# An attention stage with steps buffered four deep, three mask slots, and more small work on GpSimd

## The chip, the cores and the metric

The kernel runs on one core of a Trainium2 chip. The metric is the device time of one execution in microseconds (us), from the first to the last instruction and what lies around them; a lower time is better. Of the core, five engines matter here: TensorE (PE) multiplies matrices, VectorE (DVE) and GpSimd (POOL) do elementwise work in SBUF, ScalarE (ACT) applies functions with a scale and a bias, and SyncE (SP) issues the transfers. DVE and ACT also reach PSUM, where PE leaves its sums.

## What is computed

Four graph layers over 4096 nodes of 256 features follow each other. Layers 0 to 2 are not touched by the change. Layer 3, cut to what matters:

```python
Wh = jnp.einsum('nd,hdo->nho', x, W)                 # 4 heads of 64 features
s_i = jnp.einsum('nho,ho->nh', Wh, a[:, :fo, 0])
s_j = jnp.einsum('nho,ho->nh', Wh, a[:, fo:, 0])
e = leaky_relu(s_i[:, None, :] + s_j[None, :, :], 0.2)
attention = softmax(where(adj_with_diagonal != 0, e, -inf), axis=1)
h_prime = jnp.einsum('ijh,jho->iho', attention, Wh)
x = layernorm(x + h_prime.reshape(n, h * fo))
```

## The kernel before

The change lies in `stage_attend`, the last stage, which computes layer 3. The exponential of the leaky ReLU splits: where s_i + s_j is positive it is a product of a row factor and a column factor, and where it is negative a product of two others. So the stage needs two 0/1-like masks per head, one of the edges with a positive sum (`m_pos`) and one of the edges with a negative sum (`m_neg`), and two sets of column values (`V`): Wh times the column factor `ep` or `en`. PE multiplies masks (fp8 bytes) by values.

**Tiling.** The 4096 rows i are cut into 4 blocks of 1024 (`IB`), and each block runs through the 4 heads: 16 passes, numbered n = 0 to 15 and called heads 0 to 15 below. The 4096 columns j are 32 tiles of 128, in 8 quads of four (`QJ`), k = 0 to 7. g = 8n + k counts quads. For each quad:

- ACT makes the `step` of each of the four tiles (line 1267): the sign of s_i + s_j for 1024 rows, as bytes, from the row scores `s_bc` (spread over all partitions) and the tile's own score. From head 3 on, the step of the fourth tile of quads 1, 4 and 7 (`OWN`) is made by GpSimd instead (line 1221).
- DVE makes four `m_pos` (line 1314), each step AND pattern AND adjacency mask, and one `m_neg` over the whole quad (line 1318), and signals `neg_ready`.
- PE runs 64 matmuls of 128x130 (lines 1458 and 1460), eight row tiles by four column tiles by two masks, and adds to PSUM.

`step` holds two quads, so ACT may begin quad g only when `neg_ready` says that quad g - 2 is used. The masks hold four quads (`SLOTS`), so DVE may begin quad g when PE has finished quad g - 4.

**The end of a head.** After the masks of quad 0 of the next head, DVE takes the sums out of PSUM in four parts (`leave`, lines 1329 and 1331), each when PE has finished it; PE may write a part of the next head only when it is out. After the masks of quad 1 DVE scales and joins the two halves and adds them to x (`join`, lines 1338 to 1351). At the first head of a new block, DVE takes the statistics of the block before after quad 2 (lines 1359 and 1362) and normalises it after quad 6 (line 1379).

**Values.** The values of head 0 are made before the first head, in four units of 8 tiles. Those of heads 1, 2 and 3 are made one head ahead, in two units of 16 tiles each. A unit has three steps: `values` on DVE multiplies Wh (`WhX`) by `en` and by `ep` into the buffer `v2`, two instructions of 128x1040 (line 1281, after the masks of quads 2 and 5); `values_hi` on ACT copies each half to 16 bits (line 1235, after the steps of quads 3 and 6); `values_lo` on DVE makes the remainders (line 1290, after the masks of quads 4 and 7). `v2` has room for one such unit. The counters are `v2_ready`, `hi_done` and `low_done`.

The order on each engine is the order of the code; each engine runs its list in that order and waits on semaphores.

Of the kernel before, what the change touches and what calls it, by code (L numbers as in the profile page):

```python
# [35 lines left out]
P = 128  # L36
# [8 lines left out]
H = 4  # L45
# [14 lines left out]
IB = 1024  # L60
IT = IB // P
QJ = 4
SLOTS = 4
JOINS = 5
XW = D + 2 * H
KB = 1024
# [1029 lines left out]
def stage_attend(net, x_old, out, s_rows):  # L1096
# [15 lines left out]
    step = net.take("step", [P, 2, IB // RB, QJ, RB], I8)  # L1112
# [36 lines left out]
    first_unit = {0: 0, 1: 4, 2: 6, 3: 8}  # L1149

    with ExitStack() as ctx:  # L1151
        (x_in, step_ready, own_step, pos_ready, neg_ready, pe_done, part_done, left, joined, chain, sd_ready, normed,
         o_out, lift_ready, top_done, top_turned, rows_turned, rows_ready, rows_out, small, exps, v2_ready,
         hi_done, low_done) = sems(
            ctx, nc, "t", "x step own pos neg pe part left joined chain sd normed oout lift top ttop rturn rows "
                          "rout small exp v2 hi low")
        blk = ctx.enter_context(nc.Block())
        x_src = x_old.rearrange("(b t p) f -> b p t f", t=IT, p=P)
# [9 lines left out]
        def on_gpsimd(n, k, j):  # L1168

            return n >= H - 1 and j == QJ - 1 and k in OWN  # L1170

        def own_steps(g):

            return sum(on_gpsimd(i // nq, i % nq, QJ - 1) for i in range(g))

        def store(sp, b):
            for half in range(2):
                t = slice(half * IT // 2, (half + 1) * IT // 2)
                sp.wait_ge(normed, b * IT + t.stop)
# [28 lines left out]
        @blk.gpsimd  # L1208
        def _(pool):
            pool.memset(lifts[:, 0:1], LIFT_POS).then_inc(lift_ready, 1)  # L1210
            pool.memset(lifts[:, 1:2], LIFT_NEG).then_inc(lift_ready, 1)
            pool.memset(lifts[:, 2:3], LIFT_POS - LIFT_NEG).then_inc(lift_ready, 1)
            pool.wait_ge(small, 7)
            for n, (b, h) in enumerate(heads):
                for k in range(nq):
                    g = n * nq + k
                    if on_gpsimd(n, k, QJ - 1):
                        jt = k * QJ + QJ - 1
                        pool.wait_ge(s_in[h % 2], (n // 2 + 1) * 16)
                        pool.wait_ge(neg_ready, g - 1)  # L1220
                        pool.tensor_scalar(step[:, g % 2, :, QJ - 1], strips(s_bc[:, h % 2]),
                                           net.s_less[:, jt:jt + 1, h], -1.0, ALU.is_gt, ALU.mult)\
                            .then_inc(own_step, 1)

        def v2_tiles(i):
            h, a, z, at = units[i]
            return v2[:, :, at:at + z - a]

        @blk.scalar
        def _(act):  # L1230
            def values_hi(i):
                h, a, z, at = units[i]
                for pn in (1, 0):
                    act.wait_ge(v2_ready, 2 * i + 2 - pn)
                    act.activation(V[:, h, a:z, pn, 0], v2_tiles(i)[:, pn], ACT.Copy, scale=1.0 / LOW)\
                        .then_inc(hi_done, 1)

            def deviation(b):
                act.wait_ge(chain, b * NORM + 2 * IT)
# [12 lines left out]
            act.activation(net.ab[:, :, :, 0], t0[:], ACT.Exp, scale=1.0 - SLOPE).then_inc(exps, 1)  # L1252
            act.activation(net.ab[:, :, :, 1], t1[:], ACT.Exp, bias=lifts[:, 2:3], scale=SLOPE - 1.0).then_inc(exps, 1)
            for n, (b, h) in enumerate(heads):
                act.wait_ge(s_in[h % 2], (n // 2 + 1) * 16)
                for k in range(nq):
                    g = n * nq + k
                    if h == 0 and b and k == NORM_AT:
                        deviation(b - 1)
                    if g == 0:  # L1260
                        act.wait_ge(small, 7)
                    if g > 1:
                        act.wait_ge(neg_ready, g - 1)
                    for j in range(QJ):
                        jt = k * QJ + j
                        if not on_gpsimd(n, k, j):
                            last = act.activation(step[:, g % 2, :, j], strips(s_bc[:, h % 2]), ACT.Sign,  # L1267
                                                  bias=net.s_less[:, jt:jt + 1, h], scale=-1.0)
                    last.then_inc(step_ready, 1)
                    if n < H - 1 and k in (3, 6):  # L1270
                        values_hi(first_unit[n + 1] + k // 6)
            deviation(nib - 1)

        @blk.vector
        def _(dve):
# [17 lines left out]
            def masks(n, b, h, k):  # L1293
# [7 lines left out]
                if h == 0:  # L1301
                    dve.wait_ge(m_in[k], 16 * (b + 1))
                if on_gpsimd(n, k, QJ - 1):
                    dve.wait_ge(own_step, own_steps(g + 1))
                dve.wait_ge(step_ready, g + 1)
                if g >= SLOTS:
# [5 lines left out]
                for j in range(QJ):  # L1312
                    jt = k * QJ + j
                    last = dve.scalar_tensor_tensor(  # L1314
                        m_pos[:, slot, :, j].bitcast(U32), step[:, g % 2, :, j].bitcast(U32),
                        net.pat[:, jt, h].bitcast(U32), M[:, k, :, j].bitcast(U32), ALU.bitwise_and, ALU.bitwise_and)
                last.then_inc(pos_ready, 1)
                dve.scalar_tensor_tensor(  # L1318
                    words(m_neg[:, slot]), words(step[:, g % 2]), net.full[:].bitcast(U32), words(M[:, k]),
                    ALU.bitwise_xor, ALU.bitwise_and).then_inc(neg_ready, 1)  # L1320

            def leave(n):
# [106 lines left out]
            for n, (b, h) in enumerate(heads):  # L1429
                for k in range(nq):  # L1430
                    masks(n, b, h, k)
                    if n < H - 1:
# [110 lines left out]
```

## Time and profile before

| | before |
|---|---|
| median of three runs | 2476.11 us (2473.55 to 2477.37) |
| the profiled execution, its own time | 2475.14 us |
| its span, first to last instruction | 2473.3 us |
| PE busy in the span | 2289.0 us (93%) |
| DVE busy | 1837.7 us (74%) |
| ACT busy | 971.0 us (39%) |
| POOL busy | 218.4 us (9%) |

The shares are means over stages with different limits, so the stage itself has to be read: it begins its quads at 1856 us and PE ends at 2457 us. A matmul's end is modelled and matmuls overlap, so PE's progress is best read from the time of many of them, or from the starts. The granted clock is given as a share of 2.4 GHz; 0.5 is the lower level, 1.2 GHz.

### The profile page before, as it was taken

The numbers are of one execution on the slowest core, as the hardware profiler recorded it, in microseconds if no ns is written. First come the engines' busy times: TensorE is split into PE (matmuls) and PEld (weight loads), VectorE is DVE, ScalarE is ACT, GpSimd is POOL, SyncE is SP. The second block draws the span as 40 slices with busy tenths as digits, with TensorE's granted clock in tenths as the row PEclk, the third lists the DMA queues.
The fourth block names the chain that finished last, engine by engine and source line by source line (L and its number), as shares of the span: only waits on it lengthen the run. The fifth ranks groups of instructions, "written<-read, shape, count | busy, mean of one in ns | idle before, by whom it ended". The sixth has DMA issues, their size and how long they took to land. (4 is left out here: it accounts for less than half of the span.)

```text
span 2473.3 us, 50255 instructions
## 1 busy us (share of the span) xinstructions
PE 2289.0 (93%) x18445; PEld 2031.6 (82%) x18445; DVE 1837.7 (74%) x3874; ACT 971.0 (39%) x1078; POOL 218.4 (9%) x102
## 2 busy tenths in 40 slices
PE   8999997999999999999999999799966788879886
PEld 7888886888888888887888888688856778879886
DVE  5888886466666666667666666788867888898888
ACT  4444442100000000002455554100018888879885
POOL 0000001000000000000011111000000033333332
PEclk9999998999999999999999999899988999999998
DMA  6787884000000000001666665233340031211200
GB/s 182 252 259 243 251 261 148 10 18 10 9 17 9 18 9 23 29 0 61 200 192 198 198 189 159 73 100 102 91 149 10 10 104 36 79 52 53 76 21 18
DMA packets 240703, 242.42 MB, mean 98 GB/s; under 512 B 11878, under 2 KB 238504, under 8 KB 240552
## 3 DMA queue, kind: packets, MB, share of 16 engines
q1 hardware_dynamic: 240552, 240.47, 31.3%
q8 instruction: 87, 1.43, 0.2%
q14 instruction: 64, 0.52, 0.1%
HBM read 206.80 MB, written 33.62 MB: 97 GB/s over the span
## 5 line engine op out<-in xcount | busy, mean ns | idle before, releaser
L838 PE MATMUL ps<-S,hi 128*128 128x512 f32 x1984 | 703.2, 397 | 9.5 <-DVE lo L603 9.5
L999 DVE SCALAR_TENSOR_TENSOR acc<-ps,node,acc 128x256 f32<-128x256 f32 x1024 | 444.4, 479 | 238.3 <-PE ps L1064 208.6
L1458 PE MATMUL ps<-V,m_pos 128*128 128x130 f16 x4096 | 496.9, 222 | 114.4 <-DVE m_neg L1318 104.8
L840 PE MATMUL ps<-S,lo 128*128 128x256 f32 x2048 | 570.3, 281 | 0.0
L1267 ACT ACTIVATE step<-s_bc,s_less 128x1024 int8<-128x1024 f32 x473 | 497.8, 1135 | 72.4 <-DVE m_neg L1318 72.3
L1458 PEld LDWEIGHTS ps<-V,m_pos 128*128 128x128 fp8e5 x4096 | 405.9, 99 | 124.8 <-DVE m_neg L1318 121.5
L1460 PE MATMUL ps<-V,m_neg 128*128 128x130 f16 x4096 | 496.5, 223 | 0.0
L838 PEld LDWEIGHTS ps<-S,hi 128*128 128x128 f32 x1984 | 373.7, 188 | 93.9 <-issue 5.9
L1460 PEld LDWEIGHTS ps<-V,m_neg 128*128 128x128 fp8e5 x4096 | 402.0, 98 | 0.0
L1064 PE MATMUL ps<-w2hi,HT_lo 128*128 128x512 f32 x1024 | 398.4, 389 | 0.0
L1064 PE MATMUL ps<-w2lo,HT_hi 128*128 128x512 f32 x1024 | 398.4, 389 | 0.0
L1064 PE MATMUL ps<-w2hi,HT_hi 128*128 128x512 f32 x1024 | 398.3, 389 | 0.0
L840 PEld LDWEIGHTS ps<-S,lo 128*128 128x128 f32 x2048 | 388.8, 190 | 2.9
L603 DVE TENSOR_TENSOR lo<-raw,hi 128x1024 fp32r<-128x1024 f32 x256 | 311.7, 1222 | 89.5 <-ACT hi L497 87.2
L497 ACT ACTIVATE hi<-raw 128x1024 fp32r<-128x1024 f32 x256 | 268.7, 1056 | 193.8 <-PE ps L840 186.0
L1314 DVE SCALAR_TENSOR_TENSOR m_pos<-step,pat,M 128x256 uint32<-128x256 uint32 x512 | 222.3, 496 | 76.6 <-ACT step L1267 45.0
L966 ACT ACTIVATE w2hi<-w2raw 128x1024 fp32r<-128x1024 f32 x16 | 17.0, 1064 | 595.5 <-PE ps L1064 594.9
L847 PE MATMUL ps<-V,scaled_mask 128*128 128x257 f16 x2048 | 236.7, 276 | 2.1 <-DVE scaled_mask L608 2.1
L847 PEld LDWEIGHTS ps<-V,scaled_mask 128*128 128x128 bf16 x2048 | 200.2, 98 | 32.3 <-DVE scaled_mask L608 2.2
L1064 PEld LDWEIGHTS ps<-w2lo,HT_hi 128*128 128x128 f32 x1024 | 192.2, 188 | 39.9
L1064 PEld LDWEIGHTS ps<-w2hi,HT_hi 128*128 128x128 f32 x1024 | 192.2, 188 | 39.9
L1064 PEld LDWEIGHTS ps<-w2hi,HT_lo 128*128 128x128 f32 x1024 | 192.2, 188 | 39.9
(161 smaller groups left out, 1848.3 us busy)
## 6 DMA issues: line engine op xcount, KB each, us to landing
raw<-in_adj_t SPq DMA_DIRECT2D x256, 512.0 KB, 4.4
mask<-m SPq DMA_DIRECT2D x128, 128.0 KB, 3.0
raw<-mask SPq DMA_DIRECT2D x128, 128.0 KB, 2.0
M<-mask SPq DMA_DIRECT2D x32, 512.0 KB, 4.4
x<-xn SPq DMA_DIRECT2D x48, 256.0 KB, 5.3
w2raw<-in_w SPq DMA_DIRECT2D x32, 256.0 KB, 2.9
xr<-x SPq DMA_DIRECT2D x32, 256.0 KB, 3.9
s_bc<-s_rows SPq DMA_DIRECT2D x16, 512.0 KB, 3.7
```

The lines of the kernel that those rows point to most:

```text
L497: act.activation(hi[:, k % RING], raw[:, k % RING], ACT.Copy).then_inc(hi_ready, 1)
L603: dve.tensor_tensor(lo[:, k % RING], raw[:, k % RING], hi[:, k % RING].bitcast(F32), ALU.subtract).then_inc(lo_ready, 1)
L838: pe.matmul(ps[:, bank, :], hi[:, k % RING, j, part], S[:, jt, :], start=go, stop=False)
L840: last = pe.matmul(ps[:, bank, 0:D], lo[:, k % RING, j, part], S[:, jt, 0:D], start=False, stop=False)
L847: last = pe.matmul(ps[:, bank, 0:D + 1], lo[:, k % RING, j, part], V[:, jt, q], start=go and q == 0, stop=end and q == 1)
L966: act.activation(whi[:, par].rearrange("p c (k f) -> p c k f", k=2), raw[:, par], ACT.Copy)\
L999: dve.scalar_tensor_tensor(acc[:, n], ps[:, n % 8, k * D:(k + 1) * D], node[:, n, ds(2 * q + k, 1)], acc[:, n], ALU.mult, ALU.add).then_in ...
L1064: last = pe.matmul(ps[:, n % 8, :], a[:, c, cols], w[:, par, c], start=(m == 0), stop=(m == 5))
L1267: last = act.activation(step[:, g % 2, :, j], strips(s_bc[:, h % 2]), ACT.Sign, bias=net.s_less[:, jt:jt + 1, h], scale=-1.0)
L1314: last = dve.scalar_tensor_tensor(m_pos[:, slot, :, j].bitcast(U32), step[:, g % 2, :, j].bitcast(U32), net.pat[:, jt, h].bitcast(U32), M[ ...
L1458: pe.matmul(ps[:, t, 0:W2], m_pos[:, slot, t // 2, j, part].bitcast(F8), V[:, h, jt, 0].rearrange("p q f -> p (q f)"), start=go, stop=stop)
L1460: return pe.matmul(ps[:, t, W2:2 * W2], m_neg[:, slot, t // 2, j, part].bitcast(F8), V[:, h, jt, 1].rearrange("p q f -> p (q f)"), start=F ...
```

## The change

1. `step` holds four quads instead of two (`AHEAD`): ACT, and GpSimd for its steps, may begin quad g when quad g - 4 is used. The masks hold three quads instead of four. Together they take as much SBUF as before.
2. The `values` multiplications of heads 1 to 3 move from DVE to GpSimd, one instruction per tile of 128x65: 32 per unit, 192 in all, in a list that stands before GpSimd's steps. A unit begins when `low_done` says that DVE has made the low halves of all units before it. `values_hi` and `values_lo` come after quads 3 and 7 instead of 3 and 6, and 4 and 7.
3. From head 3 on, GpSimd makes the fourth step of quads 1, 3, 5 and 7: 52 steps instead of 39.
4. In heads 0 to 2, DVE makes the fourth step of quads 1 and 6 (`EARLY`), right before the masks of that quad.

```diff
-SLOTS = 4
+SLOTS = 3
+AHEAD = 4
...
-    OWN = (1, 4, 7)
+    OWN = (1, 3, 5, 7)
+    EARLY = (1, 6)
...
+            for i in range(first_unit[1], len(units)):
+                h, a, z, at = units[i]
+                pool.wait_ge(low_done, 2 * i)
+                for pn, e in ((1, en), (0, ep)):
+                    for jt in range(a, z):
+                        last = pool.tensor_scalar(v2_tiles(i)[:, pn, jt - a], WhX[:, jt, h], e[:, jt, h:h + 1], LOW,
+                                                  ALU.mult, ALU.mult)
+                    last.then_inc(v2_ready, 1)
...
-                        pool.wait_ge(neg_ready, g - 1)
-                        pool.tensor_scalar(step[:, g % 2, :, QJ - 1], strips(s_bc[:, h % 2]),
+                        pool.wait_ge(neg_ready, g + 1 - AHEAD)
+                        pool.tensor_scalar(step[:, g % AHEAD, :, QJ - 1], strips(s_bc[:, h % 2]),
...
-                    if g > 1:
-                        act.wait_ge(neg_ready, g - 1)
+                    if g >= AHEAD:
+                        act.wait_ge(neg_ready, g + 1 - AHEAD)
...
-                    if n < H - 1 and k in (3, 6):
-                        values_hi(first_unit[n + 1] + k // 6)
+                    if n < H - 1 and k in (3, 7):
+                        values_hi(first_unit[n + 1] + k // 7)
...
+                if on_vector(n, k, QJ - 1):
+                    jt = k * QJ + QJ - 1
+                    dve.wait_ge(s_in[h % 2], (n // 2 + 1) * 16)
+                    at_least(dve, neg_ready, g + 1 - AHEAD)
+                    dve.tensor_scalar(step[:, g % AHEAD, :, QJ - 1], strips(s_bc[:, h % 2]), net.s_less[:, jt:jt + 1, h],
+                                      -1.0, ALU.is_gt, ALU.mult).then_inc(own_step, 1)
...
-                        if k in (2, 5):
-                            values(first_unit[n + 1] + k // 5)
-                        if k in (4, 7):
-                            values_lo(first_unit[n + 1] + k // 7)
+                    if n < H - 1 and k in (3, 7):
+                        values_lo(first_unit[n + 1] + k // 7)
```

On DVE, the middle of head 1 before, from the masks of quad 2 (`m_pos`, `m_neg`) on; `v_99` is the buffer v2:

```order
L1314 SCALAR_TENSOR_TENSOR m_pos_9457<-step_9456,pat_60,M_65 128x4x64 x4
L1318 SCALAR_TENSOR_TENSOR m_neg_9458<-step_9456,full_61,M_65 128x1024
L1281 SCALAR_TENSOR_TENSOR v_99_9459<-WhX_7833,en_9474 128x1040
L1281 SCALAR_TENSOR_TENSOR v_99_9459<-WhX_7833,ep_9473 128x1040
L1314 SCALAR_TENSOR_TENSOR m_pos_9457<-step_9456,pat_60,M_65 128x4x64 x4
L1318 SCALAR_TENSOR_TENSOR m_neg_9458<-step_9456,full_61,M_65 128x1024
L1314 SCALAR_TENSOR_TENSOR m_pos_9457<-step_9456,pat_60,M_65 128x4x64 x4
L1318 SCALAR_TENSOR_TENSOR m_neg_9458<-step_9456,full_61,M_65 128x1024
L1290 SCALAR_TENSOR_TENSOR V_9455<-V_9455,v_99_9459 128x16x65 x2
```

The same place after, from the masks of quad 3 to those of quad 6:

```order
L1340 SCALAR_TENSOR_TENSOR m_pos_9457<-step_9456,pat_60,M_65 128x4x64 x4
L1344 SCALAR_TENSOR_TENSOR m_neg_9458<-step_9456,full_61,M_65 128x1024
L1309 SCALAR_TENSOR_TENSOR V_9455<-V_9455,v_99_9459 128x16x65 x2
L1340 SCALAR_TENSOR_TENSOR m_pos_9457<-step_9456,pat_60,M_65 128x4x64 x4
L1344 SCALAR_TENSOR_TENSOR m_neg_9458<-step_9456,full_61,M_65 128x1024
L1340 SCALAR_TENSOR_TENSOR m_pos_9457<-step_9456,pat_60,M_65 128x4x64 x4
L1344 SCALAR_TENSOR_TENSOR m_neg_9458<-step_9456,full_61,M_65 128x1024
L1328 TENSOR_SCALAR step_9456<-s_bc_66,s_less_59 128x4x256
L1340 SCALAR_TENSOR_TENSOR m_pos_9457<-step_9456,pat_60,M_65 128x4x64 x4
```

The two multiplications into v2 are gone from DVE, the low halves (V) come one quad earlier, and a step of DVE's own stands before the masks of quad 6.

On POOL, the end of its list before, from its last small settings of the start (`lifts`) on, and after:

```order
L1210 MEMSET lifts_9481 128x1
L1211 MEMSET lifts_9481 128x1
L1212 MEMSET lifts_9481 128x1
L1221 TENSOR_SCALAR step_9456<-s_bc_66,s_less_59 128x4x256 x39
L1151 UNCONDITIONAL_BRANCH
```

```order
L1226 MEMSET lifts_9481 128x1
L1234 TENSOR_SCALAR v_99_9459<-WhX_7833,en_9474 128x65 x16
L1234 TENSOR_SCALAR v_99_9459<-WhX_7833,ep_9473 128x65 x16
L1234 TENSOR_SCALAR v_99_9459<-WhX_7833,en_9474 128x65 x16
L1234 TENSOR_SCALAR v_99_9459<-WhX_7833,ep_9473 128x65 x16
...
L1244 TENSOR_SCALAR step_9456<-s_bc_66,s_less_59 128x4x256 x52
```

The six units of 32 small multiplications (two of the six are shown) stand ahead of all of POOL's steps, and there are 13 steps more.

## Rows read from the trace of the kernel before

**Rows 1.** Windows, heads 0, 1, 2, then 3 to 15: length, engines' busy time, PEclk

```profile
1863.40:1903.90 40.50, 32.63 (x514) 31.61 (x515) 32.78 (x51) 39.48 (x39) 0.00 (x0) 0.96 0.04 15
1903.90:1947.40 43.50, 32.65 (x513) 31.44 (x514) 38.11 (x62) 37.65 (x37) 0.00 (x0) 0.96 0.04 14
1947.40:1991.60 44.20, 32.64 (x513) 31.44 (x514) 38.88 (x62) 36.96 (x36) 5.98 (x1) 0.96 0.10 37
1991.60:2457.40 465.80, 402.51 (x6656) 395.58 (x6656) 405.58 (x775) 390.65 (x374) 152.22 (x38) 0.98 0.17 53
```

**Rows 2.** Waits in heads 3 to 15: who for whom, total us, times, longest

```profile
ACT step L1267 <- DVE m_neg L1318: 69.3, 43, 2.8
PE ps L1458 <- DVE m_neg L1318: 60.7, 35, 2.6
...
PE ps L1458 <- DVE u L1331: 5.4, 6, 2.8
```

**Rows 3.** Timeline of PE in head 10, first matmuls of quads 1 and 2

```profile
2250.58 0.23 PE L1458 MATMUL ps<-V,m_pos 128*128 128x130 f16 x1 [0.49 <-DVE m_neg L1318]
...
2256.95 0.23 PE L1458 MATMUL ps<-V,m_pos 128*128 128x130 f16 x1 [2.45 <-DVE m_neg L1318]
```

**Rows 4.** Timeline of DVE in head 8: u parts, masks, join, masks, statistics

```profile
2170.14 0.42 DVE L1329 TENSOR_SCALAR u<-ps 128x260 f32<-128x260 f32 x1
...
2173.33 1.66 DVE L1314 SCALAR_TENSOR_TENSOR m_pos<-step,pat,M 128x256 uint32<-128x256 uint32 x4
...
2176.11 1.23 DVE L1338 TENSOR_TENSOR u<-u,ab 128x1040 f32<-128x1040 f32 x1
...
2179.68 1.67 DVE L1314 SCALAR_TENSOR_TENSOR m_pos<-step,pat,M 128x256 uint32<-128x256 uint32 x4
...
2182.46 2.71 DVE L1359 BATCH_NORM_STATS2 stats<-x_odd 128x6 f32<-128x256 f32 x8
...
2185.77 1.64 DVE L1314 SCALAR_TENSOR_TENSOR m_pos<-step,pat,M 128x256 uint32<-128x256 uint32 x4
```

**Rows 5.** Windows of PE alone, one quad each: length, busy, PEclk, DMA

```profile
2250.65:2254.30 3.65, 3.65 (x64) 1.00 0.00 0
...
2222.50:2227.50 5.00, 5.00 (x64) 0.71 0.01 3
```

**Rows 6.** Steps on POOL: all 39 (ns least, median, most), two in the timeline, DVE beside

```profile
L1221 POOL TENSOR_SCALAR step<-s_bc,s_less x39: 3701/3702/6182, 1985.0 to 2445.8; 128x1024 int8<-128x1024 f32 x39
...
2206.85 6.18 POOL L1221 TENSOR_SCALAR step<-s_bc,s_less 128x1024 int8<-128x1024 f32 x1 [7.11 <-DVE m_neg L1318]
...
2256.81 2.45 DVE L1314 SCALAR_TENSOR_TENSOR m_pos<-step,pat,M 128x256 uint32<-128x256 uint32 x4
...
2257.06 4.11 POOL L1221 TENSOR_SCALAR step<-s_bc,s_less 128x1024 int8<-128x1024 f32 x1 [12.73 <-DVE m_neg L1318]
```

**Rows 7.** Timeline: other POOL work in an earlier stage, beside DVE and alone

```profile
1214.53 1.23 DVE L603 TENSOR_TENSOR lo<-raw,hi 128x1024 fp32r<-128x1024 f32 x1
...
1214.74 1.92 POOL L477 TENSOR_TENSOR v<-h,rr 128x512 f32<-128x512 f32 x1 [7.50 <-ACT rr L534]
...
1553.52 1.04 POOL L477 TENSOR_TENSOR v<-h,rr 128x512 f32<-128x512 f32 x1 [8.59 <-ACT rr L534]
1554.50 0.19 POOL L478 COPY v<-rr 128x2 f32<-128x2 f32 x1
```

**Rows 8.** Timeline of ACT in head 0: 16 steps, two copies of values

```profile
1856.13 16.72 ACT L1267 ACTIVATE step<-s_bc,s_less 128x1024 int8<-128x1024 f32 x16
1872.85 2.24 ACT L1235 ACTIVATE V<-v 128x1040 f16<-128x1040 f32 x2
```

**Rows 9.** Timeline of DVE in head 0: a multiplication of values, two low halves

```profile
1871.59 1.23 DVE L1281 SCALAR_TENSOR_TENSOR v<-WhX,en 128x1040 f32<-128x1040 f32 x1
...
1882.11 2.38 DVE L1290 SCALAR_TENSOR_TENSOR V<-V,v 128x1040 f16<-128x1040 f16 x2
```

**Rows 10.** DVE's lines by form: a conversion of the same size, us in all, mean ns

```profile
L614 DVE TENSOR_SCALAR m<-raw 128x1024 uint8<-128x1024 f32 x128 | 88.0, 687 | 7.9 <-DMA mask<-m 7.9
```

More of the change, by code:

```diff
@@ L1111, in stage_attend @@
     net.start(net.AT_MASK + net.size(M.shape, U8))
-    step = net.take("step", [P, 2, IB // RB, QJ, RB], I8)
+    step = net.take("step", [P, AHEAD, IB // RB, QJ, RB], I8)
     m_pos = net.take("m_pos", [P, SLOTS, IB // RB, QJ, RB], U8)
@@ L1151, in stage_attend @@
     with ExitStack() as ctx:
-        (x_in, step_ready, own_step, pos_ready, neg_ready, pe_done, part_done, left, joined, chain, sd_ready, normed,
+        (x_in, step_ready, pool_step, own_step, pos_ready, neg_ready, pe_done, part_done, left, joined, chain, sd_ready, normed,
          o_out, lift_ready, top_done, top_turned, rows_turned, rows_ready, rows_out, small, exps, v2_ready,
          hi_done, low_done) = sems(
-            ctx, nc, "t", "x step own pos neg pe part left joined chain sd normed oout lift top ttop rturn rows "
+            ctx, nc, "t", "x step pool own pos neg pe part left joined chain sd normed oout lift top ttop rturn rows "
                           "rout small exp v2 hi low")
@@ L1170, in on_gpsimd, with on_vector, pool_steps @@
             return n >= H - 1 and j == QJ - 1 and k in OWN
+        def on_vector(n, k, j):
+            return n < H - 1 and j == QJ - 1 and k in EARLY
         def own_steps(g):
+            return sum(on_vector(i // nq, i % nq, QJ - 1) for i in range(g))
+        def pool_steps(g):
             return sum(on_gpsimd(i // nq, i % nq, QJ - 1) for i in range(g))
@@ L1213, in _ @@
             pool.wait_ge(small, 7)
+            pool.wait_ge(exps, 2)
+            for i in range(first_unit[1], len(units)):
+                h, a, z, at = units[i]
+                pool.wait_ge(low_done, 2 * i)
[4 more added lines that the diff above has]
+                    last.then_inc(v2_ready, 1)
             for n, (b, h) in enumerate(heads):
@@ L1219, in _ @@
                         pool.wait_ge(s_in[h % 2], (n // 2 + 1) * 16)
-                        pool.wait_ge(neg_ready, g - 1)
-                        pool.tensor_scalar(step[:, g % 2, :, QJ - 1], strips(s_bc[:, h % 2]),
+                        pool.wait_ge(neg_ready, g + 1 - AHEAD)
+                        pool.tensor_scalar(step[:, g % AHEAD, :, QJ - 1], strips(s_bc[:, h % 2]),
                                            net.s_less[:, jt:jt + 1, h], -1.0, ALU.is_gt, ALU.mult)\
[L1223 to L1227, printed above, removed]
+                            .then_inc(pool_step, 1)
         @blk.scalar
@@ L1261, in _ @@
                         act.wait_ge(small, 7)
-                    if g > 1:
-                        act.wait_ge(neg_ready, g - 1)
+                    if g >= AHEAD:
+                        act.wait_ge(neg_ready, g + 1 - AHEAD)
                     for j in range(QJ):
                         jt = k * QJ + j
-                        if not on_gpsimd(n, k, j):
-                            last = act.activation(step[:, g % 2, :, j], strips(s_bc[:, h % 2]), ACT.Sign,
+                        if not on_gpsimd(n, k, j) and not on_vector(n, k, j):
+                            last = act.activation(step[:, g % AHEAD, :, j], strips(s_bc[:, h % 2]), ACT.Sign,
                                                   bias=net.s_less[:, jt:jt + 1, h], scale=-1.0)
                     last.then_inc(step_ready, 1)
-                    if n < H - 1 and k in (3, 6):
-                        values_hi(first_unit[n + 1] + k // 6)
+                    if n < H - 1 and k in (3, 7):
+                        values_hi(first_unit[n + 1] + k // 7)
             deviation(nib - 1)
@@ L1314, in masks @@
                     last = dve.scalar_tensor_tensor(
-                        m_pos[:, slot, :, j].bitcast(U32), step[:, g % 2, :, j].bitcast(U32),
+                        m_pos[:, slot, :, j].bitcast(U32), step[:, g % AHEAD, :, j].bitcast(U32),
                         net.pat[:, jt, h].bitcast(U32), M[:, k, :, j].bitcast(U32), ALU.bitwise_and, ALU.bitwise_and)
@@ L1318, in masks @@
                 dve.scalar_tensor_tensor(
-                    words(m_neg[:, slot]), words(step[:, g % 2]), net.full[:].bitcast(U32), words(M[:, k]),
+                    words(m_neg[:, slot]), words(step[:, g % AHEAD]), net.full[:].bitcast(U32), words(M[:, k]),
                     ALU.bitwise_xor, ALU.bitwise_and).then_inc(neg_ready, 1)
```

4 lines of the change are left out of this document (3 added, 1 removed).

## The prediction

> **What bounds the kernel now.** I read the table of windows first, then the waits, then the timelines of three engines. The change touches only the attention stage, 1863 to 2457 us of the span. Heads are numbered n = 0 to 15 (four blocks of four heads); k = 0 to 7 is the quad inside a head. The first three heads take 40.5, 43.5 and 44.2 us, the other thirteen 465.8 us together, 35.8 each [rows 1]. One quad of matmuls is 64 instructions in 3.65 us at full clock [rows 5], 3.73 with the step to the next quad, so a head can't be shorter than 8 x 3.73 = 29.9 us. What lies above that is TensorE (PE) waiting. In heads 3 to 15 PE waits 60.7 us for m_neg and 5.4 us for u, 66.1 in all; ScalarE (ACT) waits 69.3 us for VectorE (DVE), because only two steps fit in its buffer [rows 2]. That last wait is the one the change aims at, but ACT's wait is not PE's. In head 10, where DVE comes in time, PE still waits 0.49 us before quad 1 and 2.45 us before quad 2 [rows 3], 2.9 in all. Its cause is DVE's own order: after a head's end come four parts of u (3.2 us), a quad of masks (2.78), the join (3.6), and masks again [rows 4]; no step is late there. So 2.9 us of waiting per head stay, whatever the buffers are. Of the 66.1 us, 13 x 2.9 = 38 are of that kind and 28 can be had at most by earlier steps.
>
> **Steps four deep, fourth step of quads 1, 3, 5, 7 on GpSimd (heads 3 to 15).** ACT makes 28 instead of 29 steps per head at 16.72 / 16 = 1.045 us [rows 8]: 29.3 us, under DVE's load of 8 x 2.78 + 3.2 + 3.6 = 29.0 plus what GpSimd costs it and plus the statistics. With four buffers ACT works through DVE's 6.8 us of u and join, so I take ACT's lateness as gone. What is late next is DVE. Three mask slots instead of four cost nothing in my working: DVE makes a quad in 2.78 us and PE uses one in 3.73, but the row of u parts stops DVE after quad 0 of the next head anyway, so it never gets three ahead there.
>
> What is new is the port. A step on GpSimd (POOL) takes 3.70 us when DVE doesn't use two SBUF inputs, 4.11 or 6.18 when it does, and the four m_pos beside one take 2.45 us instead of 1.66 [rows 4, 6]: DVE loses 0.79 us. In the old order most of them began while DVE waited for ACT. Now the step of quad 5 is released by m_neg of quad 1 (the slot count, g + 1 - 4), exactly when DVE begins the join, and that is on the path to quad 2: +0.79 us in each head. The steps of quads 1, 3 and 7 are released inside stretches where DVE is ahead of PE (after quads 5, 7 and 3) and I cost them at nothing there; the cover is DVE's 3.73 - 2.78 = 0.95 us per quad, and if it is gone each costs 0.79.
>
> The port itself shows in an earlier stage: a POOL multiply begun 0.21 us after a two-input DVE one takes 1.92 us, and 1.04 alone [rows 7], so POOL waits for DVE's instruction to end. The other way round DVE waits only 0.79 us for a step of 3.70. The Trainium skill (SBUF — State Buffer, "Who interferes with whom") says that such two instructions contend and that the second one "fully blocks" until the first finishes. The trace agrees with it for POOL and not for DVE; by the rule as written, a hit would cost DVE about 3.7 us instead of 0.79.
>
> Sum of PE's waiting in heads 3 to 15 after. Seven plain heads (n = 3, 6, 7, 10, 11, 14, 15): 2.9 + 0.79 = 3.7. Three heads with statistics after quad 2 (n = 4, 8, 12): the eight statistics and their sums take 3.3 us [rows 4], then 2.87 us for the masks, against one PE quad of 3.73: 2.3 more, and about 0.6 from steps that meet DVE while it catches up: 6.6. The heads behind those (n = 5, 9, 13), which DVE enters late because of the norm: 4.5. Together 25.9 + 19.8 + 13.5 = 59.2, against 66.1: -6.9 us. Then the clock. The granted clock of these heads is 0.98 on average [rows 1], some 19 us at 1.2 GHz, and one such stretch makes 64 matmuls in 5.00 instead of 3.65 us [rows 5], after the 2.5 us wait of quad 2. The waits before quad 2 grow to 3.2 us, so I expect one more such stretch than now: +1.4. **Term: -5.5 us.** Bounds: if no POOL step holds DVE, 7 x 2.9 + 3 x 5.2 + 3 x 3.5 = 46.4, -19.7, and with half of the slow stretches gone -23; if every step hits, PE's waits add up to 66 again, and four more slow stretches make it +5.
>
> **Values on GpSimd (heads 0 to 2).** DVE loses two multiplications of 1.23 us per unit [rows 9], 2.3 us in sequence, two units per head: 4.6 us less. It gains two steps per head (quads 1 and 6). No such step ran on DVE; the nearest rows are a conversion of the same size (0.69 us [rows 10]) and a 128x1040 two-input multiply (1.23 us [rows 9]); I take 0.8, nearer to the first since it too has one tensor input, so 1.6 per head. ACT makes 30 steps and four copies, 31.4 + 4.3 = 35.6 us [rows 8]. By these engines alone a head would take 36 to 37 us. But the values form a chain of their own: one buffer v2 serves all units, so POOL may begin unit i + 1 only when DVE has made the low half of unit i, then multiplies 32 tiles (time T), ACT copies the second half (1.1), DVE makes the low half (1.2). From POOL's end at quad 7 to its end one head later: ACT's copy and first quad of steps 1.2 + 4.2, DVE's masks of quads 0 to 3 11.1, u parts 3.2, join 3.6, step 0.8 and low halves 2.3, all in order, then a whole T for the second unit: about 27.4 + T with handovers. (The other unit of the head is multiplied beside this, with 19 us to do so.) At 43.5 and 44.2 us now, the change gains in these heads only if T is under 16.5.
>
> T is 32 small instructions of 128x65. Per element POOL takes 1.04 / 512 = 2.0 ns in a multiply and 3.70 / 1024 = 3.6 ns in a step [rows 6, 7], and a copy of two elements takes 0.19 us [rows 7]: between 0.13 and 0.42 us each. I take 0.3: 9.6 us alone. Beside them DVE makes four quads of masks, 12 us of two-input instructions without a pause, 21 of them. A POOL instruction waits for the end of the one that runs; of the meetings in the trace it mostly entered at the second boundary (4.11), in three cases at the fifth (6.18). If one enters at each boundary, 21 are done in 12 us and 11 follow in 3.3: T = 15.3. If one enters at every second, T = 18.5; if hardly any, 12 + 9.6 = 22. I take 15.3, since a small read should fit between two DVE instructions: heads 1 and 2 take 42.7, -0.8 and -1.5; head 0, where only one unit lies on the chain, -1.2. **Term: -3.5 us**, between -16 (T = 10) and +16 (T = 22).
>
> **Sum.** The profiled execution took 2475.1 us, its span 2473.3; it is 1.0 under the median of the three runs, 2476.1. 2475.1 - 5.5 - 3.5 = 2466.1; for a median run 2467.
>
> **Rivals.**
> - *The port hardly bites.* POOL's small reads slip between DVE's, and the steps meet single-input work. T = 11 gives heads of 38.4 (-5, -6, and -3 in head 0), the later heads -23: 37 us less, **2439**. For it: the median of the 39 old steps is 3.70 us [rows 6]. Against: those began while DVE waited, which the deeper buffer ends. Chance 0.20.
> - *POOL starves behind the masks, slower.* In heads 0 to 2 POOL finds no gap while DVE works, T = 22, and DVE stands idle before the low half of each second unit: heads of 49.4, +16 with head 0, less 5.5 later: **2487**. It decides against the change from T = 18.3 on. For it: the 6.18 us step lost five boundaries in a row. Against: u parts and ACT's waits leave gaps. Chance 0.18.
> - *Nothing comes of it.* All four steps per head hit DVE on the path and PE falls to 1.2 GHz more often: the later heads give 0, the first -3: **2473**. For it: DVE's slack per quad (0.95) hardly exceeds one hit (0.79). Chance 0.20.
> - *A step holds DVE for all of its 3.70 us.* The hit in the join is then 3.7 instead of 0.8: 13 x 2.9 = 38 more, **2505**. Against: 2.45 - 1.66 = 0.79 us in every hit of the trace [rows 4, 6]. Chance 0.02. (This is what the page named above states.)
>
> **How the numbers follow.** The forecast has 0.40. A change of 0.2%, 5 us, is what a measurement of this kernel can tell. Faster: 0.85 of the forecast, the first rival and a little of the third, 0.56. Same: 0.25. Slower: most of the second, all of the fourth, 0.19. The range reaches into the first rival and to the second: 2443 to 2486; it leaves a tenth out on each side.
>
> **What would show it.** Right: in heads 3 to 15 ACT's wait for m_neg stays but DVE no longer waits for steps; PE's wait before quad 2 is 3.2 rather than 2.45 us; one instruction of the join is longer by 0.8. In heads 0 to 2 POOL's 32 tiles of a second unit take 15 us, of which DVE waits 3 or so before the low half. Wrong: tiles of 0.6 us or more each, or steps of POOL that always last 3.70 us; a DVE step of over 1.3 us; PE at half clock in most heads; or a wait on a mask slot, which would say that three are too few.

## The result, and the profile after

The changed kernel takes **2489.41 us** (median, 2486.67 to 2490.2) against 2476.11: a ratio of 1.0053 with a 95% interval of 1.004 to 1.0067, slower by 13 us. The forecast was 2467 (2443 to 2486), faster. The profiled execution took 2488.6 us, its span is 2486.8.

Windows of heads 0, 1, 2 and 3 to 15 in the changed kernel, the view of [rows 1] (length, busy time of PE, PEld, DVE, ACT, POOL, then PEclk):

```profile
1863.90:1905.20 41.30, 33.28 (x512) 32.63 (x512) 31.53 (x49) 35.77 (x35) 29.05 (x58) 0.87 0.05 14
1905.20:1952.00 46.80, 34.21 (x512) 33.84 (x512) 36.63 (x60) 35.38 (x35) 34.60 (x65) 0.83 0.04 13
1952.00:1998.80 46.80, 33.44 (x512) 32.94 (x513) 36.71 (x60) 35.41 (x35) 36.27 (x55) 0.86 0.11 35
1998.80:2471.00 472.20, 418.45 (x6656) 412.56 (x6656) 428.39 (x775) 375.93 (x361) 266.06 (x50) 0.94 0.16 52
```

Against [rows 1] heads 0 to 2 take 134.9 instead of 128.2 us (+6.7), heads 3 to 15 472.2 instead of 465.8 (+6.4). In the latter PE stands idle less than before, 472.20 - 418.45 = 53.8 us instead of 465.80 - 402.51 = 63.3. But its busy time, for the same 6656 matmuls, is 15.9 us longer, and the clock is 0.94 instead of 0.98. That is the part of the forecast that failed there.

The waits in heads 3 to 15 (who for whom: us, times, longest), then in heads 0 to 2:

```profile
POOL step L1244 <- DVE m_neg L1344: 192.7, 45, 8.6
...
ACT step L1286 <- DVE m_neg L1344: 59.2, 24, 4.0
PE ps L1481 <- DVE m_neg L1344: 52.9, 22, 3.3
...
DVE m_pos L1340 <- PE ps L1483: 12.8, 17, 1.2
PE ps L1481 <- DVE u L1357: 10.4, 3, 9.8
```

```profile
ACT V L1254 <- POOL v L1234: 28.3, 5, 7.0
...
PE ps L1481 <- DVE u L1357: 17.9, 2, 9.9
```

In heads 0 to 2 ACT waits 28.3 us for GpSimd's values, and PE 8 to 10 us at the start of heads 1, 2 and 3 (2 to 3 in the kernel before). PE is also busy 3.0 us longer there, at a lower clock (0.83 to 0.87 instead of 0.96). In the later heads DVE now meets the mask slots (12.8 us, never over 1.2 at once).

The join of head 9 in DVE's timeline (start, us), beside quad 1 of head 10, which answers to [rows 4]; then PE's first matmuls of quads 1 and 2 of head 10, which answer to [rows 3]:

```profile
2258.70 1.23 DVE L1364 TENSOR_TENSOR u<-u,ab 128x1040 f32<-128x1040 f32 x1
2259.96 1.50 DVE L1367 TENSOR_TENSOR u<-u 128x520 f32<-128x520 f32 x1
2261.49 0.20 DVE L1369 RECIPROCAL rd<-u 128x8 f32<-128x8 f32 x1
```

```profile
2258.83 0.23 PE L1481 MATMUL ps<-V,m_pos 128*128 128x130 f16 x1
...
2265.98 0.29 PE L1481 MATMUL ps<-V,m_pos 128*128 128x130 f16 x1 [3.24 <-DVE m_neg L1344]
```

The addition in the join (L1367) takes 1.50 us, and so it does in each of heads 3 to 15; without a step of GpSimd beside it, it takes 0.70. The wait before quad 2 has grown from 2.45 to 3.24. (Counted from the start of the last matmul to the start of the next, less one step, it is 2.6 before and 3.4 after; counts below are made in this way.)

GpSimd's value tiles in all (ns least, median, most), and a stretch of head 1 (start, us, x how many):

```profile
L1234 POOL TENSOR_SCALAR v<-WhX,en x96: 321/324/1519, 1855.4 to 1979.7; 128x65 f32<-128x65 f32 x96
L1234 POOL TENSOR_SCALAR v<-WhX,ep x96: 321/383/2254, 1862.0 to 1989.4; 128x65 f32<-128x65 f32 x96
```

```profile
1931.56 1.82 POOL L1234 TENSOR_SCALAR v<-WhX,en 128x65 f32<-128x65 f32 x4
...
1937.14 2.25 POOL L1234 TENSOR_SCALAR v<-WhX,ep 128x65 f32<-128x65 f32 x1
...
1939.46 3.49 POOL L1234 TENSOR_SCALAR v<-WhX,ep 128x65 f32<-128x65 f32 x9
```

DVE beside them:

```profile
1931.34 1.86 DVE L1340 SCALAR_TENSOR_TENSOR m_pos<-step,pat,M 128x256 uint32<-128x256 uint32 x4
...
1936.80 1.33 DVE L1344 SCALAR_TENSOR_TENSOR m_neg<-step,full,M 128x1024 uint32<-128x1024 uint32 x1
1938.05 1.23 DVE L1309 SCALAR_TENSOR_TENSOR V<-V,v 128x1040 f16<-128x1040 f16 x1
```

Alone, nine tiles take 3.49 us, one every 0.39. Beside four m_pos one tile gets in at each boundary (four in 1.82). The tile that met m_neg and the low half behind it took 2.25. A unit of 32 tiles takes 19.5 to 19.7 us from the third unit on.

### The profile page after: what moved, and what is told of

The parts are those of the page before. It is cut to its first block and busy times, and to the rows that moved or that the text cites. A ratio compares the mean times of both kernels' runs of the same rounds, so it can differ in the third digit from the quotient of the medians.

```text
span 2486.8 us, 50452 instructions
## 1 busy us (share of the span) xinstructions
PE 2307.5 (93%) x18445; PEld 2053.0 (83%) x18445; DVE 1855.7 (75%) x3868; ACT 949.7 (38%) x1059; POOL 433.3 (17%) x307
## 5 line engine op out<-in xcount | busy, mean ns | idle before, releaser
L1481 PE MATMUL ps<-V,m_pos 128*128 128x130 f16 x4096 | 516.9, 227 | 108.9 <-DVE m_neg L1344 80.3
L1483 PE MATMUL ps<-V,m_neg 128*128 128x130 f16 x4096 | 516.5, 228 | 0.0
L1481 PEld LDWEIGHTS ps<-V,m_pos 128*128 128x128 fp8e5 x4096 | 417.9, 102 | 116.2 <-DVE m_neg L1344 115.1
L1286 ACT ACTIVATE step<-s_bc,s_less 128x1024 int8<-128x1024 f32 x454 | 476.3, 1137 | 59.2 <-DVE m_neg L1344 59.2
L1483 PEld LDWEIGHTS ps<-V,m_neg 128*128 128x128 fp8e5 x4096 | 413.8, 101 | 0.0
L1244 POOL TENSOR_SCALAR step<-s_bc,s_less 128x1024 int8<-128x1024 f32 x52 | 273.5, 5261 | 192.8 <-DVE m_neg L1344 192.7
L1340 DVE SCALAR_TENSOR_TENSOR m_pos<-step,pat,M 128x256 uint32<-128x256 uint32 x512 | 230.4, 511 | 42.9 <-ACT step L1286 22.3
```

The costliest lines, as they stand in the source:

```text
L1244: pool.tensor_scalar(step[:, g % AHEAD, :, QJ - 1], strips(s_bc[:, h % 2]), net.s_less[:, jt:jt + 1, h], -1.0, ALU.is_gt, ALU.mult)\
L1286: last = act.activation(step[:, g % AHEAD, :, j], strips(s_bc[:, h % 2]), ACT.Sign, bias=net.s_less[:, jt:jt + 1, h], scale=-1.0)
L1340: last = dve.scalar_tensor_tensor(m_pos[:, slot, :, j].bitcast(U32), step[:, g % AHEAD, :, j].bitcast(U32), net.pat[:, jt, h].bitcast(U32) ...
L1481: pe.matmul(ps[:, t, 0:W2], m_pos[:, slot, t // 2, j, part].bitcast(F8), V[:, h, jt, 0].rearrange("p q f -> p (q f)"), start=go, stop=stop)
L1483: return pe.matmul(ps[:, t, W2:2 * W2], m_neg[:, slot, t // 2, j, part].bitcast(F8), V[:, h, jt, 1].rearrange("p q f -> p (q f)"), start=F ...
```

## The experiments

One table holds what is read below: the median of the runs, the ratio to the kernel before, timed beside it, with its interval, the length of heads 0 to 2, and for heads 3 to 15 length, PE's busy time and the rest (idle), from the windows, and the quads at half clock. Such a quad is one that lasts over 3.92 us from the start of its first to the start of its last matmul; the others take 3.67 to 3.69 in the kernel before and in the changed one.

| kernel | us | ratio | heads 0-2 | heads 3-15 | busy | idle | half-clock quads |
|---|---|---|---|---|---|---|---|
| before | 2476.1 | | 128 | 465.8 | 402.5 | 63.3 | 5 |
| changed | 2489.4 | 1.0053 | 135 | 472.2 | 418.5 | 53.8 | 14 |
| values on VectorE | 2481.5 | 1.0018 (1.0008 to 1.0028) | 129 | 472.6 | 419.3 | 53.3 | 14 |
| half the tiles | 2469.9 | 0.9976 (0.9966 to 0.9985) | 116 | 472.3 | 421.5 | 50.8 | 15 |
| step at quad 4 | 2477.6 | 1.0004 (0.9994 to 1.0013) | 135 | 461.4 | 411.5 | 49.9 | 11 |
| depth alone | 2464.6 | 0.9957 (0.994 to 0.9974) | 127 | 456.3 | 410.9 | 45.4 | 11 |
| longer join | 2488.7 | 1.0051 (1.0034 to 1.0068) | 130 | 477.7 | 413.8 | 63.9 | 12 |
| before, shifted | 2478.1 | 1.0005 (0.9996 to 1.0015) | 130 | 467.4 | 414.1 | 53.3 | 13 |
| changed, shifted | 2490.4 | 1.0057 (1.004 to 1.0074) | 138 | 472.4 | 417.2 | 55.2 | 13 |
| depth, later copies | 2451.5 | 0.9905 (0.9889 to 0.9922) | 116 | 454.3 | 406.1 | 48.2 | 8 |
| depth, one own step | 2457.3 | 0.9927 (0.9911 to 0.9944) | 127 | 448.8 | 410.7 | 38.1 | 11 |
| both of these | 2444.7 | 0.9877 (0.986 to 0.9893) | 115 | 448.5 | 410.3 | 38.2 | 11 |
| and the join later | 2414.2 | 0.975 (0.9734 to 0.9766) | 115 | 419.1 | 397.4 | 21.7 | 3 |
| and two own steps | 2409.1 | 0.9729 (0.9713 to 0.9746) | 115 | 412.5 | 397.1 | 15.4 | 3 |

### Heads 0 to 2: is it the values on GpSimd?

**Values on VectorE**: the changed kernel, with the multiplications and the copies where they stood before.

```diff
-            for i in range(first_unit[1], len(units)):
-                ...pool.tensor_scalar(v2_tiles(i)...)
+                        if k in (2, 5):
+                            values(first_unit[n + 1] + k // 5)
```

> The changed kernel with one part undone: the values of heads 1 to 3 are multiplied on VectorE again, at their old places (after quads 2 and 5, copies after 3 and 6, low halves after 4 and 7). Everything else stays as changed. Theory (the chain of 32 small GpSimd multiplications, T = 19.6 us, sets the length of heads 0 to 2): these heads fall from 134.9 us to 116-122 us in sum, since VectorE's own load (39.9 us a head with its two steps) sets them; heads 3 to 15 stay at 472 us; the whole 2472-2478 us. Rival (the deeper buffers or VectorE's own steps made heads 0 to 2 longer, not the tiles): they stay above 130 us and the whole at 2485-2491 us.

Heads 0 to 2 fall by 6.2 us, to 128.7, about what they were before, and not to the 116 to 122 that I expected; the later heads stay as they are, and the whole, 2481.5, lies between the two ranges. So GpSimd's values cost 6.2 of the 6.7 us. Depth alone (below) has 127.4 us here: the deeper buffer gains 0.8, and VectorE's own steps cost 1.3.

**Half the tiles**: only every second tile is multiplied.

```diff
-                    for jt in range(a, z):
+                    for jt in range(a, z, 2):
```

> The changed kernel in which GpSimd multiplies only every second tile of the values (16 of 32 instructions per unit); the other half of the values of heads 1 to 3 is left out. Theory: a head in this stage lasts 27.4 us plus the time T of the second unit on GpSimd; T falls from 19.6 to 9 to 10, other limits take over, heads 0 to 2 fall from 134.9 us to 115 to 121, and the whole to 2470 to 2476. Rival: the order of the work on VectorE (its own steps, the places of the low halves) is what is late; then heads 0 to 2 stay at 130 or more and the whole at 2485 or more.

Heads 0 to 2 fall to 116 us and the whole to 2469.9, as the theory has it, though T does not: the second unit of a head takes 13.6, not 9 to 10. In the timeline of head 1 (POOL; both halves of that unit):

```profile
1916.87 7.29 POOL L1234 TENSOR_SCALAR v<-WhX,en 128x65 f32<-128x65 f32 x8 [13.06 <-DVE V L1309]
1924.26 6.24 POOL L1234 TENSOR_SCALAR v<-WhX,ep 128x65 f32<-128x65 f32 x8
```

All 16 fall beside DVE's work, at 0.85 us each. The prediction's formula, 27.4 + T, gives 41.0 for heads that took 40.6 and 40.1, and 47.0 with T = 19.6 for heads of 46.8.

**Depth, later copies**: the kernel before with four steps and three mask slots (depth alone, below), and the copies of values later.

```diff
-                    if n < H - 1 and k in (3, 6):
-                        values_hi(first_unit[n + 1] + k // 6)
+                    if n < H - 1 and k in (5, 7):
+                        values_hi(first_unit[n + 1] + k // 7)
...
+                        if k in (5, 7):
+                            values_lo(first_unit[n + 1] + k // 7)
                         if k in (2, 5):
                             values(first_unit[n + 1] + k // 5)
-                        if k in (4, 7):
-                            values_lo(first_unit[n + 1] + k // 7)
```

> The kernel before with four steps buffered and three mask slots (as in e3), and in heads 0 to 2 ScalarE's copies after quads 5 and 7 and the low halves after quads 5 and 7, so that VectorE has made the values well before ScalarE comes to copy them. Theory: with four steps buffered ScalarE runs ahead of VectorE and then stands before its copy until VectorE has made the values, so it loses what it was ahead; with the copies later, heads 0 to 2 fall from e3's 127.4 us to 116 to 121 and the whole to 2454 to 2459. Rival: something else (VectorE's own work of 38 us per head, PE's sums) sets these heads; then 125 or more, and 2462 to 2467 as in e3.

Heads 0 to 2 fall from 127 to 116 us, and the whole, 2451.5, is 2.5 us under the theory's range. ACT's wait for the values, in heads 0 to 2 of depth alone, then here:

```profile
ACT V L1236 <- DVE v L1282: 12.5, 5, 5.0
```

```profile
ACT V L1236 <- DVE v L1282: 0.5, 1, 0.5
```

The kernel before has 9.2 us of this wait in these heads. What ACT gained by two more step slots it lost again before its copy, and the depth gave next to nothing there until the copies moved.

### Heads 3 to 15: waits or clock?

**Depth alone**: the kernel before, and of the change only this.

```diff
-SLOTS = 4
+SLOTS = 3
+AHEAD = 4
```

> The kernel before with the buffers alone changed: steps four deep, masks three; values on VectorE and GpSimd's steps at quads 1, 4 and 7 as before. Theory (depth takes away the lateness of ScalarE; the losses come from the tiles in heads 0 to 2 and from the step of quad 5 in the join): heads 0 to 2 take 118-124 us instead of 128.1, heads 3 to 15 443-452 us instead of 465.7 with 4-7 slow quads; the whole 2447-2460 us. Rival (the lower clock comes with the deeper buffers): 12 or more slow quads in heads 3 to 15, these take 460 us or more, the whole 2462-2472 us.

2464.6 us, 5 us over the theory's range and inside the rival's, and faster than both kernels; heads 3 to 15 (456.3 us) and their 11 half-clock quads lie between the two. Idle falls from 63.3 to 45.4, close to the 46.4 of the prediction's bound "if no POOL step holds DVE"; but busy time rises by 8.4 though no wait before quad 2 is longer. Heads 3 to 15:

```profile
1989.00:2445.30 456.30, 410.88 (x6656) 405.11 (x6656) 414.52 (x776) 387.72 (x373) 217.57 (x38) 0.96 0.17 55
```

**Step at quad 4**: the changed kernel, with GpSimd's third step of a head one quad earlier, so that it is released a quad before the join.

```diff
-    OWN = (1, 3, 5, 7)
+    OWN = (1, 3, 4, 7)
```

> The changed kernel with one number changed: GpSimd's third step of a head is that of quad 4 instead of quad 5, so it is released after the masks of quad 0, when VectorE reads PSUM (u parts), and not when the join begins. Theory (the step of quad 5 holds the join by 0.65-0.8 us, PE's wait before quad 2 grows from 2.6 to 3.4 us, and after the longer wait PE runs a quad at 1.2 GHz in nearly every head): the join is short again, the wait is 2.6 us, slow quads in heads 3 to 15 fall from 14 to 4-7, those heads from 472 to 444-454 us, the whole 2463-2472 us. Rival (the lower clock comes with the deeper buffers, whatever the wait before quad 2): the wait is 2.6 us, but 12 or more slow quads stay, heads 3 to 15 take 460-463 us, the whole 2476-2481 us.

The addition in the join of head 9, then the window of heads 3 to 15:

```profile
2255.21 0.70 DVE L1367 TENSOR_TENSOR u<-u 128x520 f32<-128x520 f32 x1
```

```profile
1998.90:2460.30 461.40, 411.52 (x6656) 405.31 (x6656) 421.63 (x775) 375.50 (x361) 266.26 (x50) 0.96 0.17 53
```

It takes 0.70 us again, and the wait before quad 2 is 2.6. The length of heads 3 to 15 and the whole, 2477.6, are the rival's; the half-clock quads fall from 14 to 11 only, between the two theories. Heads 3 to 15 are 10.8 us shorter. 13 hits of 0.80 are 10.4; but on PE the 10.8 are 3.9 of idle and 7.0 of busy time, so this run does not separate the longer wait from the half clock behind it.

**Longer join**: the kernel before, with one multiply of the join made twice.

```diff
+                c.join()
+                c.step(dve.tensor_tensor(u[:, :, 1, 0:FO], u[:, :, 0, 0:FO], rd[:]..., ALU.mult))
```

> The kernel before with a join that is 0.75 us longer: one of its multiplications is done twice, with the same result. Nothing of the change is in it. Theory (a wait of 3.4 us before quad 2 brings PE to 1.2 GHz in nearly every head, a wait of 2.6 us in fewer than half): slow quads in heads 3 to 15 rise from 5 to 10 or more, the whole rises by 15 x 0.75 = 11 us and 7-12 us of clock, to 2494-2500 us. Rival (the clock doesn't hang on the length of that wait): slow quads stay at 3-7, the whole rises by 11 us alone, to 2485-2489 us.

The count of half-clock quads rises to 12, as the theory says, but the time is the rival's: heads 3 to 15 are 11.9 us longer, and 13 multiplies of 0.69 us, 0.73 with the handover, are 9.5 of it. Seven more quads at half clock leave 2.4 us at most.

**Before, shifted**: one pause of 1.7 us in head 3, nothing else.

```diff
+                if n == H - 1 and k == 0:
+                    for j in range(QJ):
+                        dve.scalar_tensor_tensor(m_pos[:, slot, :, j]..., ALU.bitwise_and).then_inc(pause, 1)
+                    dve.wait_ge(pause, QJ)
```

> The kernel before, in which VectorE makes the four m_pos of quad 0 of head 3 twice (some 1.7 us of pause, once), so that all of heads 3 to 15 begin later by that much and are otherwise the same. Theory: whether TensorE drops to 1.2 GHz after a wait of a given length depends on when the wait falls, so the number of half-clock quads in heads 3 to 15 (5 before) comes out different, 8 or more or 2 or less, with the same waits; the time changes by 1.7 us plus 1.4 for each. Rival: the length of the wait alone decides; then 4 to 6 half-clock quads and 1.7 us slower than the kernel before.

Windows of PE alone in quad 2 of heads 6, 7 and 10 (length, busy, PEclk), of the kernel before, then of this one:

```profile
2113.50:2117.20 3.70, 3.70 (x64) 1.00 0.02 4
2147.90:2151.80 3.90, 3.78 (x65) 1.00 0.49 132
2256.90:2260.70 3.80, 3.75 (x65) 1.00 0.02 4
```

```profile
2115.15:2120.50 5.35, 5.35 (x66) 0.68 0.01 3
2149.70:2154.90 5.20, 5.20 (x65) 0.69 0.48 120
2258.75:2264.00 5.25, 5.25 (x64) 0.68 0.01 3
```

The waits before these quads are 2.6 us in both, and yet there are 13 half-clock quads instead of 5: when a wait falls matters, not its length alone. The theory's price fell, though. Eight quads more should have cost 11 us. By the medians the kernel is slower by 1.9 us, about the pause; by the two profiled executions heads 3 to 15, behind the pause, are 1.6 longer. Heads 3 to 15:

```profile
1993.30:2460.80 467.50, 413.96 (x6656) 407.89 (x6654) 405.85 (x776) 390.65 (x374) 152.29 (x38) 0.95 0.17 53
```

Against [rows 1] PE is busy 11.5 us longer and idle 9.8 us less. ACT's wait for m_neg is 71.0 us, nearly the 69.3 of [rows 2]. This fits a pace that ACT and DVE set in that kernel, tied by two step slots: what PE loses at half clock it saves at the waits before quad 7 and before quads 0 and 1 of the next head (0.44 before quad 1 in most plain heads instead of 0.61 to 1.35).

**Changed, shifted**: the same pause in the changed kernel.

> The changed kernel with the same pause in quad 0 of head 3. Theory that waits of 3.4 us before quad 2 drop the clock nearly always: still 12 to 16 half-clock quads in heads 3 to 15 (14 in the changed kernel), 1.7 us slower, give or take 3. Rival: there too it is a matter of when the waits fall, and half or less of them drop it: 9 or fewer, 5 us faster or more.

13 half-clock quads instead of 14 and 1.0 us more: there this shift leaves the count nearly as it was. Quad 2 of heads 6, 7 and 10 of the changed kernel itself:

```profile
2120.20:2126.60 6.40, 6.40 (x65) 0.55 0.01 3
2156.30:2161.60 5.30, 5.28 (x64) 0.68 0.61 160
2266.00:2271.30 5.30, 5.30 (x65) 0.69 0.01 3
```

The first is a form that no kernel with 2.6 us waits showed, half clock for nearly all of a quad's work (behind quad 2's wait). Over the runs, quad 2 was slow in 5 to 11 of 13 heads after waits of 2.6 us and in 9 to 12 after 3.4.

### What a better version does

**Depth, one own step**: depth alone, with one step per head on GpSimd instead of three. **Both**: this and the later copies.

```diff
-    OWN = (1, 4, 7)
+    OWN = (4,)
```

> As e3 (the kernel before, four steps buffered, three mask slots), but GpSimd makes one step per head (quad 4) instead of three; ScalarE makes 31 instead of 29, 32.4 us per head. Theory: GpSimd's steps are what is late in the later heads, since they meet VectorE's two-input instructions on the port and starve behind them; without two of three, the 2 us wait before quad 7 of the heads with statistics goes, heads 3 to 15 fall from e3's 455.9 us to 443 to 450 and the whole to 2450 to 2459. Rival: ScalarE with 31 steps becomes late; then heads 3 to 15 stay at 454 or more and the whole at 2463 or more.

> e5 and e7 together: four steps buffered, three mask slots, later copies and low halves in heads 0 to 2, one step per head on GpSimd from head 3 on. Theory: both gains add, since they lie in different heads: 116 to 121 us in heads 0 to 2, 443 to 450 in heads 3 to 15, 2440 to 2452 in all. Rival: neither gain is there, 2462 to 2467 as e3; or one only, 2450 to 2459.

Both came as the theory says: 448.8 and 448.5 us in the later heads, 2457.3 and 2444.7 in all (heads 0 to 2 of the second 1 us under its range). GpSimd's steps with one per head, then in depth alone with three (ns least, median, most):

```profile
L1222 POOL TENSOR_SCALAR step<-s_bc,s_less x13: 3703/3705/3712, 1990.0 to 2401.0; 128x1024 int8<-128x1024 f32 x13
```

```profile
L1222 POOL TENSOR_SCALAR step<-s_bc,s_less x39: 3697/3724/11829, 1972.7 to 2424.1; 128x1024 int8<-128x1024 f32 x39
```

In depth alone eight steps took over 11.7 us, one each in heads 4, 5, 8, 9, 10, 12, 13 and 14. The heads with statistics (4, 8, 12) were 38.7 us long, with 2 us of PE's waiting before quad 7; now they take 35.0, without that wait. ACT has the time for 31 steps.

**And the join later**, then **two own steps** on top (quads 3 and 6).

```diff
-                    if n and k == JOIN_AT:
+                    if n and k == (JOIN_AT if h == 0 or n < H - 1 else 5):
...
-    OWN = (4,)
+    OWN = (3, 6)
```

> e9, and in heads 3 to 15, where the head is not the first of a block, the join of the head before stands after the masks of quad 5 instead of quad 1. Theory: the 2.6 us wait before quad 2 (and the half-clock quad behind it) is not a must, as the prediction had it; it is there because the u parts and the join stand within two quads. VectorE gains 0.95 us per quad on TensorE, so after quad 5 it has 3.8 us in hand for the join's 3.6. Ten heads lose 2.6 us of waiting and 1.5 us of half clock each; but then ScalarE, with 31 steps in 32.4 us, sets a head: 32.4 instead of 34.3. Heads 3 to 15 fall from 448.3 to 425 to 435 us, the whole from 2444.6 to 2421 to 2431. Rival: the wait only moves to quad 6; then 445 or more and 2441 or more.

> e10 with two steps per head on GpSimd (quads 3 and 6) instead of one (quad 4). ScalarE makes 30, 31.4 us per head; VectorE has 29.0 us and up to two hits of 0.8. Theory: ScalarE is the bound in e10, so each of the ten heads gains about 1 us more: 10 us under e10. Rival: the hits and GpSimd's lateness take it back; same as e10 within 4 us or slower.

2414.2 us, beyond the theory's 2421 (heads 3 to 15 took 419.1, beyond its 425), and 2409.1, half of the second theory's gain. In the last kernel, heads 3 to 15, and PE's waits in them:

```profile
1978.70:2391.30 412.60, 397.03 (x6656) 393.09 (x6655) 401.98 (x776) 396.32 (x384) 214.21 (x25) 0.99 0.19 60
```

```profile
PE ps L1459 <- DVE m_neg L1319: 14.1, 8, 2.4
```

The wait before quad 2 and the half clock behind it are gone in the ten heads where the join moved. This version is 67 us faster than the kernel before.

## Why the prediction was wrong

**Right.** The addition in the join grew by 0.80 us (0.79 was taken), the wait before quad 2 became 3.24 (3.2), and DVE's own steps took 0.75 (0.8). DVE's waits for steps went from 27.4 + 8.8 us in heads 3 to 15 to 3.6 + 3.6, and ACT's wait for m_neg stayed (59.2). PE's waits there fell further than forecast: without the one at the start of head 3 (2.8 us before, 9.8 after) they went from 63.3 to 53.5 us in the profile's wait times, by 9.8 where the sum has 6.9. A plain head waits 3.24 us (head 10) where 3.7 was taken, since its wait before quad 1 shrank. The formula 27.4 + T held, and so did the point from which it decides: T is over 16.5, and heads 1 and 2 are slower.

**T was mis-sized: 19.6 instead of 15.3.** The text let one tile in at each boundary of DVE, 21 in 12 us, and put 11 behind them at 0.3. The boundary rule was right for m_pos (a tile of 0.38, one every 0.45). But in the second unit of head 1 this work of DVE takes 14.0 us: four quads of masks 12.0 instead of 11.1 with tiles between them, the low half 1.23, and 0.8 for DVE's own step before quad 6, which the sum did not have in this stretch. Some boundaries let no tile in: the one that met m_neg waited through the low half too (2.25). So 19 tiles took 14.5 us beside DVE, and 13 were left, which came every 0.39, 5.1 in all, instead of 11 in 3.3. Heads 0 to 2 came out at +6.7 instead of -3.5: ten of the 22 us by which the forecast missed. It is the mechanism of the second rival, at half its strength (T = 22, +16).

**The clock term: PE's busy time +15.9 instead of +1.4.** This step failed by more than its size. It took the half-clock time of one execution (5 quads) as the base and added one stretch for longer waits. The shifted kernel shows that 13 belong to the same order of work as well, with 53.3 us idle instead of 63.3, at 1.6 us more length. The other executions point the same way: in the 45 of the kernel before that were timed beside the experiments the mean granted clock was 0.971 to 0.976, and the profiled one had 0.976. So waits and half clock look like two forms of one thing in that kernel, PE's time beyond what ACT and DVE allowed, and the profile had them at one end of their range. The sum cut the one and kept the other. That its waits fell as forecast, and more, is therefore worth less than it looks: the unchanged kernel has the same idle time when shifted. In the changed kernel the half clock does cost time: with waits of 3.6 us in each, heads 7 and 10, whose slow quad takes 5.2 to 5.3 us, last 35.1 and 35.0 us, and heads 6 and 11, whose slow quad takes 6.4, last 36.2.

**What the parts do in heads 3 to 15**, by length: the depth -9.5 (465.8 to 456.3); one more step on GpSimd, that of quad 3, +5.1 (461.4); the step of quad 5, which hits the join, instead of that of quad 4, +10.8 (472.2). The text counted the hit, and counted the other three steps at nothing under a cover of 0.95 us per quad. That cover did not hold. The step of quad 3 raised PE's waits by 5.0 us, counted between matmuls, 3.7 of them before quad 1 (11.5 us in all instead of 7.8). And without the steps of quads 1 and 7 (depth, one own step) the same heads are 7.5 us shorter, mostly by the wait before quad 7.

**A floor that was none.** "2.9 us of waiting per head stay, whatever the buffers are" was true of this order of work alone. The join at quad 5 removes most of it.

**The rivals.** *The port hardly bites* falls with T. *Nothing comes of it* named what heads 3 to 15 did, steps that hold DVE on the path and PE more often at half clock, but priced it at 0 where it cost 6.4 us. *A step holds DVE for all of its 3.70 us* falls too: 0.80 in the join. On this the Trainium skill (SBUF — State Buffer, "Who interferes with whom") says that the second of two such instructions "fully blocks" until the first is done. The trace agrees in so far as GpSimd waits behind DVE, up to 8 us, and does not for DVE.

**Open.** Why a wait at one moment drops the clock and the same wait at another does not was shown to happen, not explained. The mask slots, costed at nothing, were met 17 times by DVE in heads 3 to 15 (12.8 us), which the prediction names as a sign that three are too few; no run has four slots of steps and of masks, so what they cost is not shown.

## What to carry to other kernels

Take PE's idle time and its half-clock time together, as one reserve, and ask what sets the pace behind them: where another pair of engines seems to, as in the kernel before, cutting one alone promises little, and the count of slow stretches in one trace is one draw (5 and 13 here, by a shift of 1.7 us). The small instructions handed to GpSimd got in here at most once per VectorE instruction, and not at every one, so price them by the length of VectorE's work beside them, with all that the change adds to it, and not by their own. Before a deeper buffer, look at what the engine does in order next: here it ran ahead only to stand before a copy, and the larger gain lay in moving the join to where the consumer had been fed ahead.

## What was unexpected of the hardware

GpSimd can be kept out for long: a step of 3.70 us took up to 11.82 while DVE made 15 two-input instructions in a row. And DVE can be held in work with one tensor input: of the eight instructions that normalise a block, 0.41 us each, two took 1.12 and 1.20 beside two steps of GpSimd that followed each other, in three of the four blocks. In the changed kernel:

```profile
L1244 POOL TENSOR_SCALAR step<-s_bc,s_less x52: 3697/4554/11821, 1989.8 to 2449.8; 128x1024 int8<-128x1024 f32 x52
```

```profile
L1405 DVE TENSOR_SCALAR x_odd<-x_odd,mv,r x16: 401/408/1194, 2207.4 to 2482.8; 128x256 f32<-128x256 f32 x16
```

A step under way need not hold DVE's two-input work, nor be held by it. In the kernel before, 20 of the 39 steps took 3.70 us while DVE made four m_pos at their usual 0.48 us each, for example:

```profile
2196.03 3.70 POOL L1221 TENSOR_SCALAR step<-s_bc,s_less 128x1024 int8<-128x1024 f32 x1 [9.62 <-DVE m_neg L1318]
```

```profile
2197.34 1.67 DVE L1314 SCALAR_TENSOR_TENSOR m_pos<-step,pat,M 128x256 uint32<-128x256 uint32 x4 [1.48 <-issue]
```

So the prediction misread its rows where it says that a step takes 3.70 us "when DVE doesn't use two SBUF inputs": these steps began while DVE stood still, and the 0.8 us are lost where a step gets in between DVE's instructions.
